# Ring of three half tiles for the adjacency, a left class of 24 tiles, and gathers that skip empty lanes

**Trace summary.** One profiled execution on the slowest core, in us unless ns is written; L12 is line 12 of the kernel. 1 busy time (PEld: TensorE's weight loads), 2 busy tenths in 40 slices (PEclk: granted clock), 3 DMA queues, 4 the chain that ended last, 5 costly groups with the idle time before them and its releaser, 6 DMA issues.

```text
span 1215.0 us, 19987 instructions
## 1 busy us (share of the span) xinstructions
PE 849.8 (70%) x4120; PEld 572.1 (47%) x4120; DVE 834.1 (69%) x5581; ACT 847.6 (70%) x1569; POOL 753.9 (62%) x820
## 2 busy tenths in 40 slices
PE   4657767768777776777777687777525676676675
PEld 3533434444444444444444344445315565566665
DVE  6866667877777776877676677777514444777776
ACT  4778878878888887888787787875214344676665
POOL 4533445555555555556677766777777777777774
PEclk9787878887787878787787778776556667899998
DMA  7988999999999999999999999992222233333332
GB/s 227 327 288 329 416 414 373 399 376 397 406 384 387 386 393 390 374 384 385 363 395 378 385 370 384 387 361 45 49 55 61 64 66 62 69 71 71 67 66 58
DMA packets 68718, 329.92 MB, mean 272 GB/s; under 512 B 14995, under 2 KB 39957, under 8 KB 52245
## 3 DMA queue, kind: packets, MB, share of 16 engines
q1 hardware_dynamic: 48148, 285.69, 59.6%
q0 software_dynamic: 20480, 43.29, 15.8%
HBM read 316.08 MB, written 12.85 MB: 271 GB/s over the span
## 4 chain that ended last, share of the span: by engine, by line
DMA 38%; POOL 22%; PE 12%; issue 11%; ACT 10%; DVE 5%; SPq 1%; POOLq 0%; ACTq 0%; DVEq 0%
DMA rows<-row_out 25%; POOL room L809 17%; ACT summed_half L927 8%; DMA G<-rows,gather_at 6%; PE bank L1043 5%; DMA room<-in_adj 3%; POOL G L809 3%; DMA rows<-room 2%; PE bank L1090 2%; DMA room<-rows,edge_node 2%; PE bank L1098 1%; PE bank L1135 1%; POOL rs L836 1%; SPq L713 1%; PE bank L1127 1%
## 5 line engine op out<-in xcount | busy, mean ns | idle before, releaser
L927 ACT ACTIVATE summed_half<-room 128x4096 uint8<-128x4096 int32 x128 | 461.7, 3607 | 8.5 <-DMA room<-in_adj 4.4
L809 POOL DMA_INDIRECT G<-rows,gather_at x320 | 311.1, 972 | 173.8 <-issue 84.3
L809 POOL DMA_INDIRECT room<-rows,edge_node x320 | 312.2, 976 | 96.4 <-issue 93.9
L1043 PE MATMUL bank<-room,planes 128*128 128x512 fp8e5 x1024 | 328.3, 475 | 0.0
L1043 PEld LDWEIGHTS bank<-room,planes 128*128 128x128 fp8e5 x1024 | 118.9, 117 | 187.4 <-issue 124.9
L1127 PE MATMUL bank<-H,away 128*128 (+1 forms) x640 | 105.0, 321 | 103.2 <-DVE away L1257 103.2
L1498 DVE CUSTOM_DVE_ANT_0 room<-bank,room 128x128 f32<-128x128 f32 x320 | 73.0, 287 | 115.5 <-DMA room<-rows,edge_node 106.8
L1127 PEld LDWEIGHTS bank<-H,away 128*128 128x128 f32 x640 | 91.5, 224 | 116.3 <-issue 89.2
L909 ACT ACTIVATE away<-edge_mid,neg_mid 128x320 f32<-128x320 f32 x256 | 127.9, 547 | 15.2 <-DVE neg_mid L1370 9.6
L948 ACT ACTIVATE row_out<-X,nm,rs 128x128 f32<-128x128 f32 x64 | 31.4, 491 | 126.0 <-DMA rows<-row_out 126.0
L1098 PEld LDWEIGHTS bank<-G,collect 128*128 128x128 f32 x640 | 96.7, 225 | 47.4 <-DVE collect L1264 37.1
(11 more groups left out here) (157 smaller groups left out, 1445.2 us busy)
## 6 DMA issues: line engine op xcount, KB each, us to landing
room<-in_adj SPq DMA_DIRECT2D x128, 2048.0 KB, 10.0
G<-rows,gather_at POOLq DMA_INDIRECT x320
room<-rows,edge_node POOLq DMA_INDIRECT x320, 2.7
rows<-room SPq DMA_DIRECT2D x16, 264.0 KB, 4.2
rows<-row_out SPq DMA_DIRECT2D x64, 66.0 KB, 13.3
out_rows<-hp SPq DMA_DIRECT2D x64, 64.0 KB
w0x<-in_w SPq DMA_DIRECT2D x1, 64.0 KB, 1.9
room<-in_wq SPq DMA_DIRECT2D x1, 64.0 KB, 1.8
```

The lines of the kernel that those rows point to most:

```text
L809: nc.gpsimd.indirect_dma_start(out=rows, out_offset=None, in_=table, in_offset=bass.IndirectOffsetOnAxis(ap=nodes, axis=0)).then_inc(lande ...
L927: nc.scalar.activation(summed_half[:], wide[:, par, h * HALF:(h + 1) * HALF], ACT.Copy, accum_out=entries[:, t, h:h + 1]).then_inc(halves_ ...
L1043: last = nc.tensor.matmul(words[par], planes[:, k], low_byte[:, par, k * WORDS:(k + 1) * WORDS], start=(k == 0), stop=(k == BITS - 1))
```

**Timings so far.**

| what | before |
|---|---|
| median of 3 runs | 1216.3 us (1215.48 to 1218.1) |
| profiled execution, its own time | 1216.73 us |
| its span in the profile | 1215.0 us |
| PE busy | 849.8 us (70%) |
| ACT busy | 847.6 us (70%) |
| DVE busy | 834.1 us (69%) |
| POOL busy | 753.9 us (62%) |
| DMA moved | 329.92 MB, mean 272 GB/s |
| chain that ended last | DMA 38%, POOL 22%, PE 12%, issue 11%, ACT 10%, DVE 5% |
| starts of the adjacency loads | 23.4 us (first) to 806.0 us (last) |

**Reference program.**

```python
h = jnp.maximum(_layernorm(x, axis=-1), 0.0)
x = x + _L0_gnn_ref(h, adj, L0_gnn_W, L0_gnn_a)
h = jnp.maximum(_layernorm(x, axis=-1), 0.0)
x = x + _L1_gnn_ref(h, adj, L1_gnn_Wq, L1_gnn_Wk)
...
# layer 0
h = x @ W
e = (h @ a[:D, 0])[:, None] + (h @ a[D:, 0])[None, :]
e = jnp.where(e > 0, e, NEG_SLOPE * e)
attention = jax.nn.softmax(jnp.where(adj > 0, e, MASK_VAL), axis=1)
return jax.nn.elu(attention @ h)
...
# layer 1
Qn = _cos_normalize(features @ Wq.T)
Kn = _cos_normalize(features @ Wk.T)
att = jax.nn.softmax(jnp.where(adj > 0, Kn @ Qn.T, NEG) * TEMP, axis=1)
prop_fea = att @ features
prop_fea = adj_mask * prop_fea + (1.0 - adj_mask) * features
return (1.0 - KEEP_RATIO) * prop_fea + KEEP_RATIO * features
```

**Patch.** The four half buffers of the adjacency become a ring of three, so half i is loaded when half i - 3 has been consumed, and not half i - 4; the freed room holds left rows. The left class becomes the sources in the first 24 tiles, on exactly two chunks (256 lanes), and the right class has three (384 lanes). Left rows of 44 tiles, not 30, are gathered in the stream, from step 34, not 42, and 12 more tiles', not 14, in the drain. The store of layer 1's rows has four staging buffers, not two. A lane of layer 0 that has no edge gets an index beyond the table, and the gather is issued with a bounds check that skips it; GpSimd clears the gather's tile once at the start. SyncE's loop is unrolled.

```diff
 HITS = 8
 DEEPEST = 3
 HALF = N // 2
+RING = 3
 LOWEST = 127 - 16
 SLOTS = 16
 CHUNKS = 5
 EDGES = CHUNKS * P
 SIDES = 2
 LEFT = CHUNKS // 2
-SIDE = EDGES // SIDES
-MIDDLE = SIDE - LEFT * P
-EARLY = 30
-AHEAD = 14
+FIRST_TILES = 24
+WIDTH = (LEFT * P, EDGES - LEFT * P)
+STARTS = (0, LEFT * P)
+EARLY = 44
+AHEAD = 12
 IN_DRAIN = (1, 1, 1, 1, 3, 4, 5, 5)
 LEAST_SUM = 2.0 ** -40
 TINY = 2.0 ** -100
...
+ROWS = 4
...
+SKIPPED = 16384.0
...
         X = sb("X", [P, T, D])
         H = sb("H", [P, T, D])
-        room = sb("room", [P, EARLY * LEFT * ROW + 2 * N])
-        wide = room[:, EARLY * LEFT * ROW:].bitcast(I32).rearrange("p (a n) -> p a n", a=2)
+        room = sb("room", [P, EARLY * LEFT * ROW + RING * HALF])
+        wide = room[:, EARLY * LEFT * ROW:].bitcast(I32).rearrange("p (a n) -> p a n", a=RING)
         GL = room[:, 0:T * LEFT * ROW].rearrange("p (t c r) -> p t c r", t=T, c=LEFT)
-        wide_a = wide[:, 0]
-        wide_b = wide[:, 1].bitcast(F32)
+        wide_a = room[:, CB:CB + N].bitcast(I32)
+        wide_b = room[:, CB + N:CB + 2 * N]
         w0x = sb("w0x", [P, D + 2])
         a_sb = sb("a_sb", [P, 2])
         wqk = sb("wqk", [P, 3, D])
...
-        row_out = sb("row_out", [P, 2, ROW])
+        row_out = sb("row_out", [P, ROWS, ROW])
...
+        no_edge = sb("no_edge", [P, CHUNKS])
...
                 sp.dma_start(X[:, c * CHUNK:(c + 1) * CHUNK, :],
                              xv[:, c * CHUNK:(c + 1) * CHUNK, :]).then_inc(x_loaded[c], 16)
-            def load_half(t, par, h):
-
-                after(sp, bits_ready, 2 * (t - 2) + h + 1)
-                after(sp, halves_added, 2 * (t - 2) + h + 1)
-                sp.dma_start(wide[:, par, h * (N // 2):(h + 1) * (N // 2)],
-                             adjv[t][:, h * (N // 2):(h + 1) * (N // 2)]).then_inc(adj_loaded[par][h], 16)
+            def load_half(i):
+
+                if i < 2 * T:
+                    t, h = i // 2, i % 2
+                    after(sp, bits_ready, i - RING + 1)
+                    after(sp, halves_added, i - RING + 1)
+                    sp.dma_start(wide[:, i % RING], adjv[t][:, h * HALF:(h + 1) * HALF]) \
+                        .then_inc(adj_loaded[i % RING], 16)
             def store_h(g, par):
                 after(sp, h_staged, g + 1)
...
             for g in range(GROUPS):
                 store_h(g, g % 2)
-                if g % 2:
-                    load_half(g // 4, g // 4 % 2, g // 2 % 2)
+                if g % 2 and g // 2 < RING + 4:
+                    load_half(g // 2)
             def step(s, par):
-                if not isinstance(s, int) or GROUPS // 4 <= s + 2 < T:
-                    load_half(s + 2, par, 0)
-                    load_half(s + 2, par, 1)
+                if s > 1:
+                    load_half(2 * s + RING)
+                    load_half(2 * s + RING + 1)
                 if due(s, 8):
                     after(sp, row_staged, s - 8 + 1)
-                    sp.dma_start(table1t[s - 8], row_out[:, par]).then_inc(stored1[par], 16)
+                    sp.dma_start(table1t[s - 8], row_out[:, s % ROWS]).then_inc(stored1[s % ROWS], 16)
             step(0, 0)
             sp.wait_ge(spare_ready, 2)
             sp.dma_start(rows0[0:1, :], spare0[:]).then_inc(spare_stored, 16)
             sp.dma_start(rows1[0:1, :], spare1[:]).then_inc(spare_stored, 16)
-            for s in range(1, 8):
+            for s in range(1, T + LAGS):
                 step(s, s % 2)
-            with sp.Fori(0, (T - 10) // 2, 1) as i:
-                step(i * 2 + 8, 0)
-                step(i * 2 + 9, 1)
-            for s in range(T - 2, T + LAGS):
-                step(s, s % 2)
-            for par in range(2):
-                sp.wait_ge(stored1[par], 16 * T // 2)
+            for r in range(ROWS):
+                sp.wait_ge(stored1[r], 16 * T // ROWS)
             sp.wait_ge(flag_ready, 1)
             with sp.If(sp.value_load(flag[0:1, 0:1]) != 0):
                 sp.wait_ge(u_ready, T)
...
+            nc.gpsimd.memset(G[:], 0.0).then_inc(lanes_cleared, 1)
...
                     out=rows, out_offset=None, in_=table,
                     in_offset=bass.IndirectOffsetOnAxis(ap=nodes, axis=0)).then_inc(landed, 16)
+            def gather_edges(par, c):
+
+                nc.gpsimd.indirect_dma_start(
+                    out=G[:, par, c], out_offset=None, in_=rows0,
+                    in_offset=bass.IndirectOffsetOnAxis(ap=gather_at[:, par, c:c + 1], axis=0),
+                    bounds_check=N, oob_is_err=False).then_inc(gathered[par], 16)
+
             def gather_left(first, last):
                 for k in range(first, last):
                     t, c, ph = k // LEFT, k % LEFT, k // LEFT % 4
                     if c == 0:
                         after(pool, l_gathered[ph], (t - ph) * (16 * LEFT // 4))
-                    gather(GL[:, t, c], rows1[0:N // SIDES + 1, :], edge_node[:, t, c:c + 1], l_gathered[ph])
-
-            first = 42
+                    gather(GL[:, t, c], rows1[0:FIRST_TILES * P + 1, :], edge_node[:, t, c:c + 1], l_gathered[ph])
+
+            first = FIRST_TILES + 10
             def step(s, par):
                 odd = 1 - par
                 if isinstance(s, int) and s == 4:
                     pool.wait_ge(spare_stored, 32)
+                    pool.wait_ge(lanes_cleared, 1)
                     for p in range(2):
                         pool.wait_ge(stored0[p], 16 * GROUPS // 2)
                 if due(s, 4):
                     after(pool, listed, s - 4 + 1)
                     after(pool, collected, s - 6 + 1)
                     for c in range(2):
-                        gather(G[:, par, c], rows0, gather_at[:, par, c:c + 1], gathered[par])
+                        gather_edges(par, c)
                 if due(s, 7):
                     after(pool, v_ready, s - 7 + 1)
                     nc.gpsimd.tensor_tensor(rs1[:, odd:odd + 1], ve1[:], minus_half[:, 0:1], ALU.pow) \
                         .then_inc(r_ready, 1)
                 if due(s, 4):
-                    gather(G[:, par, 2], rows0, gather_at[:, par, 2:3], gathered[par])
+                    gather_edges(par, 2)
                 if due(s, 4):
                     for c in range(3, CHUNKS):
-                        gather(G[:, par, c], rows0, gather_at[:, par, c:c + 1], gathered[par])
+                        gather_edges(par, c)
                 if isinstance(s, int) and first <= s < T:
                     done = LEFT * EARLY * (s - first) // (T - first)
                     gather_left(done, LEFT * EARLY * (s - first + 1) // (T - first))
...
             for s in range(10):
                 step(s, s % 2)
             pairs(pool, 10, first, step)
-            for par in range(2):
-                pool.wait_ge(stored1[par], 16 * T // 4)
+            for r in range(ROWS):
+                pool.wait_ge(stored1[r], 16 * FIRST_TILES // ROWS)
             for s in range(first, T):
                 step(s, s % 2)
...
             def measure(t, par, ready):
                 for h in range(SIDES):
-                    last = nc.scalar.activation(away[:, par, h * SIDE:(h + 1) * SIDE], edge_mid[:], ACT.Abs,
-                                                bias=neg_mid[:, t, h:h + 1])
+                    last = nc.scalar.activation(away[:, par, STARTS[h]:STARTS[h] + WIDTH[h]],
+                                                edge_mid[:, 0:WIDTH[h]], ACT.Abs, bias=neg_mid[:, t, h:h + 1])
                 last.then_inc(ready, 1)
             def both(g, par):
...
             def add_half(t, par, h):
-                after(act, adj_loaded[par][h], (t - par) * 8 + 16)
-                after(act, halves_added, 2 * t + h)
-                nc.scalar.activation(summed_half[:], wide[:, par, h * HALF:(h + 1) * HALF], ACT.Copy,
+                i = 2 * t + h
+                after(act, adj_loaded[i % RING], i // RING * 16 + 16)
+                after(act, halves_added, i)
+                nc.scalar.activation(summed_half[:], wide[:, i % RING], ACT.Copy,
                                      accum_out=entries[:, t, h:h + 1]).then_inc(halves_added, 1)
             for g in range(FREE, GROUPS):
...
                     act.wait_ge(halved, 1)
                 if due(s, 8):
                     after(act, m_ready, s - 8 + 1)
-                    after(act, stored1[par], (s - 8 - par) * 8)
-                    nc.scalar.activation(row_out[:, par, 0:D], X[:, s - 8, :], ACT.Relu,
+                    after(act, stored1[s % ROWS], (s - 8) // ROWS * 16)
+                    nc.scalar.activation(row_out[:, s % ROWS, 0:D], X[:, s - 8, :], ACT.Relu,
                                          bias=nm1[:, par:par + 1], scale=rs1[:, par:par + 1]) \
                         .then_inc(f_ready, 1)
                 if due(s, 6):
...
             def spread_bits(t, par, h):
-                after(pe, adj_loaded[par][h], (t - par) * 8 + 16)
+                i = 2 * t + h
```

(55 more changed lines are left out.)

**Forecast.** The prediction took DMA to bound the stream and GpSimd's gathers the end behind it. From 1216.3 us it took 35.5 us for moved gathers and 3 us for the stream: 1178 us, range 1157 to 1210.

**After the run.** New time over old: 0.9625, so faster.

The changed kernel takes 1172.3 us (1171.98 to 1173.06, four runs) where the kernel before takes 1217.2 us beside it: a ratio of 0.9625, with a 95% interval of 0.9596 to 0.9654. The span of the profiled execution falls from 1215.0 to 1170.8 us. Each time of a kernel is the median of its runs in the chip's faster state; two of the ten runs of the kernel that sends empty lanes to row 0 fell into the slower state and are left out.

A forecast was written before the change was run, and what follows sets the result against it.

The forecast's parts named there:

- The end of the kernel: Behind the stream, GpSimd's back-to-back gathers set the end; 28 moved away at 1.27 us each take off 35.5 us.
- What skipping saves: In the stream, skipping a fifth of 320 layer 0 gathers saves up to 16 us, if skipped lanes cost no transfer.
- What the moved gathers cost in the stream: The 28 left gathers moved into the DMA-bound stream add 7 us there, 0.26 us each.
- The ring: At the stream's start, a ring one half shorter has one load less ahead, costing about 6 us.
- The stores: In the stream, four store buffers shorten ScalarE's waits, but those hide behind a full DMA; no gain was counted.
- The rival: In the stream, the bounds check adds 0.6 us per layer 0 gather, 50 us in all: near 1228 us; slower 0.11.
- the other way that it named: In the stream, three half buffers leave the DMA idle, also ending near 1228 us; chance of slower 0.11.
- The stream: The stage reading the adjacency, bound by DMA, comes out near even, perhaps 3 us shorter.
- The tail: The stretch behind the stream, limited by GpSimd's gathers, gets 35.5 us shorter.

**Why the prediction's total was right and its sum was not.**

**The cause.** Two parts of the change make the time. First, lanes of a gather that hold no edge no longer all fetch one row of the table, the spare row 0: put into the old kernel alone, this takes it from 1217.6 to 1187.5 us, a ratio of 0.9758 (0.9706 to 0.9809). Second, 28 left gathers (those that fetch layer 1's rows of the first tiles) leave the run of gathers that GpSimd issues back to back at the end and go into the stream, the stage that reads the adjacency: with their schedule alone put back the changed kernel takes 1193.5 us in place of 1172.3, so they are worth some 20 us. The ring (three half buffers for the adjacency, not four) and the staging buffers (four, not two, for the store of layer 1's rows) give nothing themselves. The narrower left class (edges whose source lies in the first 24 of 64 tiles, not 32) was not run alone; with the four staging buffers and SyncE's unrolled loop, on the old ring and the old schedule, it takes the old kernel with skipping from 1187.5 to 1189.2 us, which is no difference clear of noise. The ring and the class make room for the early gathers.

**The end of the kernel: right.** The prediction said that gathers cost 1.27 us of GpSimd each, back to back, and that 28 fewer take off 35.5 us. From the last half tile of the stream to the last gather the traces show 376.0 us before and 342.8 us after, 33.2 us less, and 34.4 us less than with the schedule put back.

**What skipping saves: the step that failed.** The prediction priced a skipped lane as the mean lane of all gathers: a fifth of 320 gathers at 0.26 us of the DMA engines each, at most 16 us. Skipping alone ended the old stream 27.9 us earlier (827.1 to 799.2 us). The mean hid two kinds of lanes. All empty lanes read the same spare row, about 27 of the 128 in a gather (53.5 KB are moved with skipping and 68.0 KB without, at 528 bytes a row). In sixteen engines' time (what a gather would take with all sixteen DMA engines to itself) a gather takes 0.148 us with its empty lanes skipped, 0.296 us with them on row 0, and 0.184 us with each on a row of its own. So a lane with an edge takes 0.148 us / 101 = 1.5 ns; an empty lane that reads row 0 takes (0.296 - 0.148) / 27 = 5.5 ns; the same lane sent to a row of its own takes (0.184 - 0.148) / 27 = 1.3 ns. With rows of their own and nothing skipped the kernel takes 1174.5 us, with row 0 it takes 1218.2 us. So the saving is that of a repeated row, about four times the price of another row.

**What the moved gathers cost in the stream: too small by half.** The prediction gave 7 us, 0.26 us each. With the schedule put back the stream's last half starts at 801.2 us, with the gathers moved at 816.0 us: 14.8 us, 0.53 us each. Two things are at hand. The left gathers still send their empty lanes to row 0: from 600 to 800 us they take about (14.5% of 200 us - 84 x 0.148 us) / 47 = 0.35 us of the engines each, by the price of the other gathers in 250 to 450 us. In the kernel before the same working gives (15.7% of 200 us - 80 x 0.273 us) / 42 = 0.23 us. An estimate of why: the narrower left class has about 24/64 of 512 = 192 edges on 256 lanes, a quarter of them empty, where the wider had about 256 edges on 320 lanes, of which the left gathers fetch the first 256. The working is rough, for with every lane of layer 0 gathered, an empty one from row 0, it gives (16.0% of 200 us - 77 x 0.296 us) / 47 = 0.20 us. The other thing is GpSimd, which has only 8.3 us of waiting left in those 200 us, 0.5 us a tile, where the prediction counted on 1.6 us less 0.25. With every empty lane of layer 0 on a row of its own it has some 19 us, and the stream's last half starts no earlier (821.3 us); but there the gathers move more bytes. So which of the two holds the stream was not separated, nor were rows of their own tried for the left class.

**The ring: about the right size at the start, and mostly regained.** The prediction gave 6 us for one load less ahead. Three half buffers and four, both with skipping and the old schedule of left gathers, show it: the seventeenth half tile starts 5.6 us later with three (154.5 us against 148.9), the thirty-third 4.2 us later, and the last 0.9 us later (801.2 us against 800.3). These sizes are rough, since the traces of two kernels that are alike up to there differ by 3.3 us at the seventeenth. The whole kernel is 4 us slower with three, within the intervals. Between the kernels before and after, the thirty-third half tile is level (both 248.4 us) because skipping has gained by then what the ring cost. Without skipping, the rest of the change brings the stream's end to 861.2 us, where the old kernel has 827.1 us, and all of the gain from the shorter tail is lost: the ring and the early gathers pay only because the lanes are skipped.

**The stores: right.** The chain of work that ended last had, before, a quarter of the span on stores of layer 1's rows:

```profile
DMA rows<-row_out 25%; POOL room L809 17%; ACT summed_half L927 8%; DMA G<-rows,gather_at 6%; PE bank L1043 5%; DMA room<-in_adj 3%; POOL G L809 3%; DMA rows<-room 2%; PE bank L1090 2%; DMA room<-rows,edge_node 2%; PE bank L1098 1%; PE bank L1135 1%; POOL rs L836 1%; SPq L713 1%; PE bank L1127 1%
```

The prediction said that waits for these stores hide behind a full DMA. With two staging buffers put back the changed kernel takes 1174.1 us. In 250 to 750 us ScalarE then waits 73.1 us for stores and 3.6 us for the adjacency, where with four buffers it hardly waits for stores and 34.0 us for the adjacency. A wait named by the chain need not be the one that sets the pace.

**The rival.** The prediction's way to a slower kernel was a bounds check that adds 0.6 us to a gather. It adds 0.06 us: a gather of layer 0 has a mean of 972 ns before, 1031 ns after, and 978 ns in the changed kernel without the check. Before and then after:

```profile
L809 POOL DMA_INDIRECT G<-rows,gather_at x320 | 311.1, 972 | 173.8 <-issue 84.3
L819 POOL DMA_INDIRECT G<-rows,gather_at x320 | 329.9, 1031 | 160.1 <-issue 120.1
```

Nor do three half buffers leave the DMA idle, the other way that it named: in stretches of 50 us from 100 to 750 us the changed kernel's DMA share is never below 0.98.

**How the total came out.** The stream ended 11 us earlier, not 3: skipping gave 12 us more than it was allowed, the moved gathers took 8 us more, and the ring, by the end of the stream, cost some 5 us less; about 1 us is left for the class and the staging buffers. The tail gave 2 us less. The time was 1172.3 us where 1178 were forecast. That the total came so near is luck in part: errors of both signs cancelled, and the range held their sum.

**Reading a full DMA.** From 100 to 750 us, in stretches of 50 us, the DMA share stands between 0.94 and 1.01 in all these kernels, so this share tells neither what a packet costs nor how much is still to be had. The busy times in 250 to 450 us, with the empty lanes on row 0 and then each on a row of its own (the last two columns are the DMA share and GB/s):

```profile
250.00:450.00 200.00, 145.15 (x668) 86.35 (x666) 142.47 (x1045) 160.95 (x243) 101.71 (x113) 0.81 0.98 373
250.00:450.00 200.00, 154.32 (x716) 90.32 (x715) 156.02 (x1155) 175.19 (x265) 110.76 (x122) 0.83 0.99 403
```

The share was 0.98 with 68.9 MB on the adjacency's queue and 0.99 with 74.4 MB. The Trainium skill says on its page Perfetto Trace Analysis, section Identifying the Most-Contended Engine, that the DMA is to be judged by HBM utilization and not by occupancy, which is misleading with sixteen engines. The traces here agree: the share hardly differs, while the rate is 373 GB/s in the one and 403 GB/s in the other.

**What to carry to other kernels.**

When padding lanes of a gather all point at one spare row, price them apart from the live ones: compare bytes and engine time of a gather with and without them, and skip them or spread them over many rows before anything else is tuned; here spreading gave as much as skipping (1174.5 and 1172.3 us). Work that is moved into a stage that looks full can cost more than its mean there (here 0.53 us a gather for 0.26), so measure the stage's end with and without it. A long wait on the chain is worth removing only if no other transfer takes its place: read what the same engine waits for next.

**What the runs showed of the hardware.**

Reads of one 528-byte row in device memory, the table's row 0, some 27 in each gather of 128, took 5.5 ns each in sixteen engines' time (0.296 us for a gather), where distinct rows took 1.3 to 1.5 ns (0.184 us for a gather), with the same number of rows and a load stream beside them; the kernel's time differed by 44 us. What in the memory or in the engines makes the repeated row slow isn't shown by these runs. A bounds check that skips a fifth of the lanes makes the issue of a gather only 0.06 us longer.
